# Token numbers folded into the row marks of a mixture-of-experts routing, and the order of small operations around it

## The edit

The token number, which POOL multiplied into the marks of the tiles (`numbered`), is now multiplied into the marks of the rows (`in_row`) by DVE's own operation; `in_tile` becomes 16-bit and is used directly. In the last pair of the first attention the last reciprocals (DVE), the copy of the sixth transposed probabilities (ACT) and one product of values (PE) are issued ahead of rows and logits of the routing. In the routing, kv1 unit 0 is issued ahead of the logits of pairs 4 and 5, no longer in front of the ranks, and units 10 and 11 after the token products, no longer in front of them. POOL's clearing of V1 and its shift of the context wait for other events.

```diff
-        numbered = reg_b.part(TOP * NT * SLOTS // 2, "p (q j) -> p q j", dt=F16, q=TOP * NT)
-        in_tile = reg_b.part(TOP * NT * SLOTS, "p (q j) -> p q j", q=TOP * NT)
+        in_tile = reg_b.part(TOP * NT * SLOTS // 2, "p (q j) -> p q j", dt=F16, q=TOP * NT)
...
-        KV1_AFTER_RANK, KV1_AFTER_TOKENS = 2, 12
+        KV1_AFTER_RANK, KV1_AFTER_TOKENS = 2, 10
...
                 transposes(7)
                 if last and L is L0:
+                    values(7)
                     pe.wait_ge(sem("wr_in"), 48)
                     pe_logits(pe, 0)
                     pe_rows(pe, 1)
+                    return
...
-                    if not (first and n == 0 and L is L0):
+                    if not (L is L0 and (first and n == 0 or last and n == 7)):
                         reciprocals(n, s)
                         if not (last and n == 7):
                             row_max((n + 1) % 8, s + 1)
                     if not (first and n == 0):
                         probsT_rest((n - 1) % 8, s - 1)
+                    if L is L0 and last and n == 6:
+                        reciprocals(7, s + 1)
...
-                    if not (first and n == 0):
+                    if not (first and n == 0 or L is L0 and last and n == 7):
                         probsT_high((n - 1) % 8, s - 1)
                     if not (last and n == 7) and not (first and n == 0 and L is L0):
                         exponentials((n + 1) % 8, s + 1)
+                    if L is L0 and last and n == 6:
+                        probsT_high(6, s)
...
-            for n in range(4, PAIRS + 1):
-                if n < PAIRS:
-                    pe_rows(pe, n)
-                if n == 7:
-                    pe.wait_ge(sem("y_done"), NT)
-                if n > 4:
-                    pe_logits(pe, n - 1)
+            pe_rows(pe, 4)
+            pe_rows(pe, 5)
+            pe.wait_ge(sem("y_done"), NT)
+            pe_kv1(pe, (0,))
+            pe_logits(pe, 4)
+            pe_logits(pe, 5)
+            for n in (6, 7):
+                pe_rows(pe, n)
+                pe_logits(pe, n)
             pe.transpose(banks[:, 5, 0:E * 2 * HK], b1_rows, ident[0:E * 2 * HK, 0:E * 2 * HK]).then_inc(sem("b1_ps"), 1)
-            pe_kv1(pe, (0,))
...
-                    pe.wait_ge(sem("numbered_ready"), n // NT + 1)
                     pe.wait_ge(sem("in_row_ready"), n // 8 + 1)
-                mm = pe.matmul(banks[:, 6, 0:SLOTS], in_row[:, n, :], numbered[:, n, :], start=(n == 0),
+                mm = pe.matmul(banks[:, 6, 0:SLOTS], in_row[:, n, :], in_tile[:, n, :], start=(n == 0),
...
+            pool.wait_ge(sem("xe_ready"), NT)
             pool.memset(V1[:, :, 2, :], 0.0).then_inc(sem("v_zero"), 1)
-            pool.wait_ge(sem("o2_ps"), GROUPS)
             pool.wait_ge(sem("ctx_sum"), 2)
...
-            pool.wait_ge(sem("in_tile_ready"), 1)
-            for c in range(TOP):
-                n = slice(c * NT, (c + 1) * NT)
-                pool.tensor_tensor(numbered[:, n], in_tile[:, n], token_id.unsqueeze(2).broadcast_to([P, NT, SLOTS]),
-                                   ALU.mult).then_inc(sem("numbered_ready"), 1)
...
-                rows = dve.tensor_scalar(in_row[:, n], iota_row16, row_of[:, n:n + 1], None, ALU.is_equal)
+                rows = dve.tensor_scalar(in_row[:, n], iota_row16, row_of[:, n:n + 1], token_id[:, n % NT:n % NT + 1],
+                                         ALU.is_equal, ALU.mult)
...
-            for n in range(4, PAIRS):
-                act_rows(act, n)
+            act_rows(act, 4)
+            act_rows(act, 5)
+            act_kv1(act, (0,))
+            act_rows(act, 6)
+            act_rows(act, 7)
```

More of the change, by code:

```diff
@@ L1412, in dve_routing @@
             dve.tensor_tensor(in_tile, slot_start.unsqueeze(1).broadcast_to([P, TOP * NT, SLOTS]),
-                              start_of.unsqueeze(2).broadcast_to([P, TOP * NT, SLOTS]), ALU.is_equal)\
-                .then_inc(sem("in_tile_ready"), 1)
+                              start_of.unsqueeze(2).broadcast_to([P, TOP * NT, SLOTS]), ALU.is_equal)
             dve.wait_ge(sem("iota16_ready"), 1)
             for n in range(TOP * NT):
-                rows = dve.tensor_scalar(in_row[:, n], iota_row16, row_of[:, n:n + 1], None, ALU.is_equal)
+                rows = dve.tensor_scalar(in_row[:, n], iota_row16, row_of[:, n:n + 1], token_id[:, n % NT:n % NT + 1],
+                                         ALU.is_equal, ALU.mult)
                 if n % 8 == 7:
@@ L1435, in act_routing @@
         def act_routing(act):
-            for n in range(4, PAIRS):
-                act_rows(act, n)
+            act_rows(act, 4)
[3 more added lines that the diff above has]
+            act_rows(act, 7)
             act.wait_ge(sem("b1_ps"), 1)
             act.copy(b1, banks[:, 5, 0:E * 2 * HK].rearrange("p (e m) -> p e m", e=E)).then_inc(sem("b1_ready"), 1)
-            act_kv1(act, range(KV1_AFTER_TOKENS))
+            act_kv1(act, range(1, KV1_AFTER_TOKENS))
             act.wait_ge(sem("logit_ps"), NT)
```

## The computation

```python
x = x + tanh(g_xattn[0]) * L0_xattn(layernorm(x), ctx)      # 16 heads, 154 keys a batch
...
logits = xf @ Wr + br                                        # xf = layernorm(x), 2048 x 256; 8 experts
topk_val, topk_idx = top_k(logits, 2)
scores = softmax(topk_val)
h = einsum('nd,edh->enh', xf, W1) + b1[:, None, :]
a, g = split(h, 2)
out_e = einsum('enh,ehd->end', silu(a) * g, W2) + b2[:, None, :]
out = sum(gathered(out_e, topk_idx) * scores)
...
x = x + tanh(g_xattn[1]) * L1_xattn(layernorm(x), ctx)      # 8 heads, all 308 keys
```

## The kernel as it stood

| | us |
|---|---|
| median of three runs (934.37 to 934.48) | 934.46 |
| the profiled execution | 934.8 |
| its span | 933.0 |
| PE busy in the span | 874.0 |
| DVE busy | 558.5 |
| ACT busy | 519.4 |
| POOL busy | 351.6 |

### Profiler output for the unedited kernel

The page is one execution under the profiler, slowest core; times in us unless marked ns, Lnnn a source line. Parts: engine busy times, 40 slices in busy tenths (PEclk is TensorE's granted clock), DMA queues, the critical chain, the costliest instruction groups (busy, mean ns, idle before and its releaser), DMA issues.

```text
span 933.0 us, 20165 instructions
## 1 busy us (share of the span) xinstructions
PE 874.0 (94%) x6741; PEld 792.7 (85%) x6742; DVE 558.5 (60%) x1324; ACT 519.4 (56%) x1466; POOL 351.6 (38%) x498
## 2 busy tenths in 40 slices
PE   6989999999999989999999954999999999999996
PEld 4579999998998759999999953899999999987653
DVE  4666556556665764443434355777777776766456
ACT  6676777677775244434344461656555655652565
POOL 3173444444443132222212235756565644443000
PEclk9999999999999799999999986999999999999998
DMA  9000000420002457777677712100000000000002
GB/s 264 2 1 2 1 1 1 153 63 1 0 1 66 150 199 241 266 240 266 233 271 232 257 55 66 30 13 24 13 22 11 23 2 1 2 1 1 1 1 90
DMA packets 37601, 76.18 MB, mean 82 GB/s; under 512 B 5197, under 2 KB 23873, under 8 KB 37409
## 3 DMA queue, kind: packets, MB, share of 16 engines
q1 hardware_dynamic: 34129, 66.03, 21.6%
q0 software_dynamic: 3408, 9.31, 3.1%
HBM read 66.02 MB, written 9.31 MB: 81 GB/s over the span
## 4 chain that ended last, share of the span: by engine, by line
PE 85%; DVE 5%; DMA 3%; POOL 3%; ACT 2%; issue 2%; DVEq 0%; SPq 0%; POOLq 0%
PE banks L533 16%; PE banks L535 15%; PE banks L534 15%; PE banks L1526 14%; PE banks L571 8%; PE banks L561 5%; PE banks L425 2%; PE banks L1788 2%; PE banks L502 1%; PE banks L1799 1%; PE banks L1793 1%; PE banks L1781 1%; DMA region_a<-in_L_ffn_b 1%; POOL W L1173 1%; PE banks L540 1%
## 5 line engine op out<-in xcount | busy, mean ns | idle before, releaser
L1072 ACT ACTIVATE region_a<-banks,negmax 128x154 f32<-128x154 f32 (+1 forms) x384 | 161.9, 435 | 29.0 <-DVE negmax L866 27.7
L1526 PE MATMUL banks<-region_b,region_a 128*128 128x128 f32 x1248 | 147.5, 277 | 1.2 <-ACT region_b L1561 1.2
L1526 PEld LDWEIGHTS banks<-region_b,region_a 128*128 128x128 f32 x1248 | 144.4, 194 | 1.6 <-issue 0.9
L1238 POOL TENSOR_TENSOR region_a<-region_a,recip 128x640 f32<-128x640 f32 x64 | 80.3, 1255 | 103.6 <-DVE recip L870 103.4
L1198 POOL TENSOR_TENSOR region_a<-region_a,recip 128x512 f32<-128x512 f32 x64 | 66.7, 1042 | 138.6 <-DVE recip L870 99.6
L866 DVE TENSOR_REDUCE negmax<-banks 128x4 f32<-128x616 f32 (+1 forms) x128 | 100.5, 785 | 28.3 <-PE banks L561 15.4
L1616 DVE SCALAR_TENSOR_TENSOR region_b<-banks,region_a,region_b 128x128 f32<-128x128 f32 x156 | 44.0, 344 | 103.7 <-PE banks L1526 96.1
L571 PE MATMUL banks<-ident,region_a 128*128 128x128 f32 x640 | 94.6, 279 | 4.3 <-DVE p0T_low L876 1.2
L571 PEld LDWEIGHTS banks<-ident,region_a 128*128 128x128 f32 x640 | 72.8, 141 | 14.6 <-issue 9.8
L533 PE MATMUL banks<-xT_high,Wq_high 128*128 128x256 f32 x256 | 78.5, 307 | 3.8 <-DVE q_low L852 2.0
L1054 ACT CAST pT_high<-banks 128x640 fp32r<-128x640 f32 x64 | 44.4, 694 | 65.4 <-PE banks L571 64.6
(11 more groups left out here) (283 smaller groups left out, 2464.6 us busy)
## 6 DMA issues: line engine op xcount, KB each, us to landing
region_a<-in_L_ffn_W SPq DMA_DIRECT2D x39, 1024.0 KB, 5.0
y_slots<-region_b SPq DMA_DIRECT2D x39, 128.0 KB, 4.1
W<-in_L_ffn_W SPq DMA_DIRECT2D x1, 4096.0 KB, 15.6
out<-x SPq DMA_DIRECT2D x8, 256.0 KB, 2.2
x<-in_x SPq DMA_DIRECT2D x1, 1536.0 KB, 13.4
region_b<-in_L_xattn_Wq SPq DMA_DIRECT2D x1, 1024.0 KB, 9.4
region_b<-in_L_xattn_Wo SPq DMA_DIRECT2D x1, 1024.0 KB, 14.2
xn_rows<-region_b SPq DMA_DIRECT2D x1, 1024.0 KB, 4.6
```

The costliest lines, as they stand in the source:

```text
L1072: e = act.activation(into, source, ACT.Exp, bias=negmax[:, n % 2, u:u + 1], accum_out=sums[:, n % 2, u:u + 1])
L1238: pool.tensor_tensor(probs1[:, n % 2], probs1[:, n % 2], rc, ALU.mult).then_inc(sem("p_norm"), 1)
L1526: mm = pe.matmul(banks[:, 2 * r + part, m * P:(m + 1) * P], W1[r][:, k, cols], xgT[:, r, k, :], start=(k == 0), stop=(k == DK - 1))
```

## Measured

The kernel now needs 1.1% more time.

The changed kernel takes 943.85 us (median of 4 executions, 942.19 to 948.38) against 934.47 us before (934.37 to 935.32): a ratio of 1.0111, 95% interval 1.0088 to 1.0133, so 1.1% slower. The profiled execution is the fastest of the four.

A forecast was written before the change was run, and what follows sets the result against it. The chain of kv1 units and b2's load was taken to start the experts, which PE then bounds. Marks 1.7 us earlier, units 2.7 later, b2 1.8 shorter: 0.8 us gained, so 933.6 us, range 931.8 to 935.8.

The forecast's parts named there:

- issuing the last pair's reciprocals earlier: Last pair of the first attention: reciprocal up to 1.8 us earlier, 0.5 us taken as gained since PE's other work follows.
- Moving kv1 unit 0 away from the ranks: Rank chain: ranks wait behind this unit on PE; at most 1.9 us gained, 1.2 taken, as logits 6 and 7 await copies.
- the second multiplication costs nothing: 32 row marks on DVE, 7.34 us before: the added multiplication should cost nothing noticeable.
- POOL's work had time to spare: Routing: the work on POOL that goes was not holding anything up; no gain was put on it.
- the last kv1 unit ends 2.7 us later: After the token products: 6.97 us of units follow instead of 3.54, ending about 2.7 us later without the 1.7 gained.
- the load of b2 takes 1.8 us less: Before the first expert: b2's load, 9.92 us, meets one 1 MB transfer less; up to 2.9 us gained, 1.8 taken.
- The rival that the forecast named: Last four kv1 units partly at PE's lower clock after some 3 us idle: b2 2 to 3 us later, 936.5 us; slower: 0.12.

## Review

### Why the prediction was wrong

The forecast was 933.6 us (931.8 to 935.8), a gain of 0.8; measured were 943.85 us, a loss of 9.4.

The main cause is TensorE's clock in the last pair of the first attention. With the early reciprocals, the early copy and the product of values moved ahead of the logits, PE stands still for 2.09 us until DVE delivers the low part of an attention output; right behind that wait the granted clock falls to 0.50 and stays there for over 12 us, with PE fully busy. The pair's last stretch takes 25.26 us in place of 19.72. With 14 useless products put into that wait the clock stayed at 1.00 and the stretch took 19.76 us, and the whole kernel's ratio to before fell from 1.0111 to 1.0051. With the old order there, the rest of the change kept and the clock at 1.00 throughout, the stretch took 18.25 us. So the new order costs 1.5 us by its waits and 5.5 us by the low clock behind them; the kernel before, with a short low stretch of some 4 us, stood 1.5 us above its own full-clock time, which leaves the 5.5 us of difference. With this part of the change alone, the kernel before became 0.6% slower (1.0042 to 1.0079).

Point by point:

- The step that failed: the forecast took 0.5 us as gained from issuing the last pair's reciprocals earlier, and had no term for the copy and the product of values that were moved with them, nor for the clock there. The reciprocal did come 1.4 us earlier (288.44 for 289.87), but it stood ahead of nothing that PE was waiting for. The same move put ACT's copy of probabilities ahead of its copy of attention outputs, so that the output's low part came 1.3 us later (DVE starts on it at 289.91 us, before at 288.61), and this is what the product now at the head of PE's queue waits for. Most of the longer wait is ACT's doing: with PE's old order put back and the early work of DVE and ACT kept, PE still stood for 1.85 us, where before the change it stood for 0.87. PE's own new order adds the rest: the logits' input was complete at 290.36 us, and they ran at 292.31, behind nine products of values. The Trainium skill, page "TensorE: Matmul & The Clock Gate", section "Step-by-step: what each phase is for", says that products stay in program order and only weight loads are pulled ahead; the trace agrees, by these 1.95 us. The term stood at 0.5 us gained; measured were 5.5 us lost.
- Moving kv1 unit 0 away from the ranks, taken as 1.2 us gained, failed too. The ranks came 11.97 us after the last attention output in place of 10.99. With only this order changed the kernel is 0.3% slower (1.0016 to 1.0048), and its ranks start 11.2 us after the output, where they start after 9.6 us with the old order (in the kernel before with only the marks changed): the unit's 1.7 us and two waits of 0.7 us for copies now lie in front of the last logits, which lie in front of everything, and those logits run at the low clock (1.88 us for 1.06). The forecast had named the waits and sized them too small. It had also read the unit's 3.71 us as the unit's length, though they were taken at a granted clock of 0.50; at 1.00 the unit takes 1.7 us.
- That the second multiplication costs nothing and POOL's work had time to spare: right. The marks took 7.23 us for 7.34, and with them alone the ratio was 0.9999.
- That the last kv1 unit ends 2.7 us later counted from the marks: 2.6 measured. That the load of b2 takes 1.8 us less: 1.9 measured. Both sizes held in the profile; that b2 was shorter because it met one transfer less was not tested. Units 10 and 11 decided little: with them put back ahead of the token products, the routing part (marks and order of units) still cost 0.4%.
- The rival that the forecast named was the right mechanism in the wrong place: the lower clock was expected in the last four kv1 units, where it stayed at 1.00, and priced at 2 to 3 us. It came ahead of that, in the last pair, and, in the kernel with the routing part of the change alone (marks and order of the kv1 units), behind the wait for the first expert's activations. There PE waited 2.9 us, and the clock was at 0.86 and 0.71 in the two stretches from 352 to 360 us; with that wait filled by 20 useless products it was 1.00, the way to the next layer was 1.8 us shorter, and the 0.4% became 0.2% (the intervals, 1.0023 to 1.0059 and 1.0005 to 1.0029, overlap a little). In the changed kernel itself PE waited 3.44 us at that place, and the clock stayed at 1.00.

Three things are not settled. One is the share of each of the moves inside the last pair in the time of the whole kernel. The second is what sets whether and how long the clock stays low: its length did not follow the length of the wait. Behind the same wait of 0.86 to 0.87 us in the old order of the last pair, two profiles have a low stretch of 3 to 4 us and four have none; behind 1.85 us it lasted 4 us, behind 2.09 us 13 us in both profiles, and behind 3.44 us there was none, though behind 2.90 and 3.73 us at that same place, in other kernels, it lasted 3 to 4 us. The filled wait shows what the low clock costs, not why it lasted so long. The third is the 2.0 us by which the medians differ more (9.4) than the spans of the two profiled executions (7.4): the three executions of after that were not profiled had lower mean clocks, 0.963 to 0.970 for 0.971, and no trace says where.

### What to carry to other kernels

Before moving a product ahead of others on TensorE, ask which of its inputs comes last once the other engines are reordered too: a wait at the head of the queue blocks what was ready behind it, and here a wait that grew from 0.87 to 2.09 us went with 1.5 us lost by the order and 5.5 us through the clock. Look at the granted clock of each stretch, not only at the busy share, and try a fill of useless products in a suspect wait: it parts a clock loss from a dependency. Then compare both orders at the same clock, or the cost of the order is lost in that of the clock. Where small steps form a chain (transpose, copy, product), issuing them pair by pair adds each copy's latency (waits of 0.67 and 0.68 us here), while other work between them hides it.

### What the runs showed of the hardware that was not expected

- A wait of 2.09 us was followed, in both profiles that have it, by a fall to 1.2 GHz that outlasted 12 us of fully busy PE (three stretches of 4.00 of 4.00 at 0.50). After a wait of 1.85 us, in the profiled execution of the kernel with PE's old order and the early work of DVE and ACT, the clock was back at 1.00 by 296 us, and after one of 3.44 us in the changed kernel it did not fall (1.00 from 356 to 368 us). The Trainium skill, page "TensorE: Matmul & The Clock Gate", section "What's actually happening", has it that "the default state is throttled, and activity releases the throttle". The falls behind waits, and their absence in the three profiles in which a wait was filled, agree with it. The wait of 3.44 us without a fall and the 12 us at 0.50 with a full busy share show that, here, neither the length of a wait nor the busy share of the profile told the clock.
- Executions of one kernel on one chip spread: the kernel before took 930.8 to 932.3 us with a mean clock of 0.978, and 933.5 to 936.1 with 0.973 to 0.977. A difference of 0.3% between two single executions says nothing here.
- The second operation with a second operand per partition in a 16-bit operation of 128x128 on DVE cost nothing that shows: 32 of them took 7.23 us with it and 7.34 without.
